# Reordering a DRAM scratch from partition-major to block-major

### What does this kernel compute?

```python
a = x @ Wa + ba
b = x @ Wb + bb
g = sigmoid(x @ Wg + bg)
update = einsum('jic,jkc->ikc', a, b)      # one product over j for each channel
y = x + (g * update) @ Wo + bo
out = layernorm(y) * gamma + beta
```

### Which lines change?

The axes b (block) and p (partition) of the scratch change places. Before, the 12 blocks of one partition, row tile and group lie side by side (12 KB); after, the 128 partitions of one block, row tile and group do (128 KB). The store's code stays as it is and follows the new layout; the load names three axes in place of two. Sizes, waits and order of all transfers are the same.

```diff
-    ab_scratch = ab_store[:, 0:group_values].rearrange("g (t p b f) -> g t p b f", t=ROW_TILES, p=P, b=AB_BLOCKS)
+    ab_scratch = ab_store[:, 0:group_values].rearrange("g (t b p f) -> g t p b f", t=ROW_TILES, p=P, b=AB_BLOCKS)
...
             def load_part(part):
                 group, tile = divmod(part, ROW_TILES)
-                sp.dma_start(c.ring[part % RING][:, :, :, :].rearrange("p b c i -> p (b c i)"),
-                             ab_scratch[group, tile].rearrange("p b f -> p (b f)")).then_inc(part_in[part % RING], 16)
+                sp.dma_start(c.ring[part % RING][:, :, :, :].rearrange("p b c i -> p b (c i)"),
+                             ab_scratch[group, tile]).then_inc(part_in[part % RING], 16)
```

### Where does the old version spend its time?

The page is one execution under the profiler, slowest core; times in us unless marked ns, Lnnn a source line. Parts: engine busy times, 40 slices in busy tenths (PEclk is TensorE's granted clock), DMA queues, the critical chain, the costliest instruction groups (busy, mean ns, idle before and its releaser), DMA issues.

```text
span 832.3 us, 14288 instructions; the slowest of 8 cores (815.5 to 832.3 us)
## 1 busy us (share of the span) xinstructions
PE 775.4 (93%) x5760; PEld 734.8 (88%) x5760; DVE 484.2 (58%) x1456; ACT 182.6 (22%) x394; POOL 142.6 (17%) x66
## 2 busy tenths in 40 slices
PE   4999999999999989999989999888969999999993
PEld 4999999998999989999989999888868788888882
DVE  1675686765776765767746731001000688888887
ACT  0000000000000000000000001000011499999996
POOL 0000000000000000000000000000000088888885
PEclk9899999999999999999999999999998999999998
DMA  7999999699997799996899999999997145555423
GB/s 186 313 273 335 325 286 321 204 280 329 323 306 251 227 268 326 316 310 207 249 298 312 284 278 331 342 340 344 346 342 276 52 152 204 203 197 191 170 102 152
DMA packets 84114, 219.56 MB, mean 264 GB/s; under 512 B 4816, under 2 KB 54992, under 8 KB 75984
## 3 DMA queue, kind: packets, MB, share of 16 engines
q1 hardware_dynamic: 82608, 218.12, 80.4%
q10 hardware_dynamic: 1440, 0.53, 0.5%
HBM read 151.52 MB, written 67.11 MB: 263 GB/s over the span
## 4 chain that ended last, share of the span: by engine, by line
PE 52%; DMA 24%; ACT 16%; DVE 4%; issue 3%; ACTq 0%; DVEq 0%
PE banks L406 32%; DMA ring<-ab_scratch 12%; PE banks L146 12%; ACT o_t L554 10%; DMA ab_scratch<-stage 9%; PE banks L449 6%; ACT x_t L540 5%; DMA x_piece<-in_x_cols 2%; DMA bias_ab<-in_L_conv_ba 1%; DVE resident L579 1%; ACT gate L537 1%; DVE stage L579 1%; DMA w_ab<-in_L_conv_Wb 1%; PE banks L435 1%; PE banks L489 1%
## 5 line engine op out<-in xcount | busy, mean ns | idle before, releaser
L406 PE MATMUL banks<-w_ab,x_piece 128*128 128x128 f32 x3072 | 368.1, 278 | 18.1 <-DMA w_ab<-in_L_conv_Wb 6.7
L406 PEld LDWEIGHTS banks<-w_ab,x_piece 128*128 128x128 f32 x3072 | 358.3, 195 | 19.6 <-DMA x_piece<-in_x_cols 7.6
L579 DVE TENSOR_TENSOR resident<-banks,bias_ab 128x512 f32<-128x512 f32 x192 | 132.2, 688 | 168.3 <-PE banks L406 78.8
L782 POOL TENSOR_TENSOR o_t<-o_t,gamma_b 128x1024 f32<-128x1024 f32 x30 | 71.0, 2365 | 678.8 <-ACT o_t L554 678.8
L449 PE MATMUL banks<-ring 128*128 128x256 f32 x512 | 133.8, 417 | 17.2 <-DMA ring<-ab_scratch 17.0
L449 PEld LDWEIGHTS banks<-ring 128*128 128x128 f32 x512 | 125.9, 335 | 25.1 <-DMA ring<-ab_scratch 23.5
L146 PE MATMUL banks<-resident 128*128 128x128 f32 x1024 | 132.8, 276 | 5.2 <-DVE u_all L161 3.5
L146 PEld LDWEIGHTS banks<-resident 128*128 128x128 f32 x1024 | 123.3, 192 | 7.0 <-DVE u_all L161 4.3
L525 ACT ACT_TABLE_LOAD x1 | 1.3, 1283 | 508.2 <-PE banks L449 508.2
L554 ACT ACTIVATE o_t<-banks,shift,scale 128x128 f32<-128x128 f32 x256 | 95.6, 459 | 1.3 <-DVE shift L704 1.2
L579 DVE TENSOR_TENSOR stage<-banks,bias_ab 128x512 f32<-128x512 f32 x128 | 86.9, 679 | 0.0
(11 more groups left out here) (28 smaller groups left out, 299.7 us busy)
## 6 DMA issues: line engine op xcount, KB each, us to landing
x_piece<-in_x_cols SPq DMA_DIRECT2D x160, 512.0 KB, 11.0
ab_scratch<-stage SPq DMA_DIRECT2D x48, 1024.0 KB, 11.1
ring<-ab_scratch SPq DMA_DIRECT2D x32, 1536.0 KB, 19.0
x_t<-in_x_tokens SPq DMA_DIRECT2D x16, 1024.0 KB, 6.0
out_dram<-o_t SPq DMA_DIRECT2D x15, 1024.0 KB, 3.9
out_dram<-o_t SPq DMA_DIRECT2D x4, 256.0 KB, 2.3
w_ab<-in_L_conv_Wb ACTq DMA_DIRECT2D x1, 64.0 KB, 5.9
bias_ab<-in_L_conv_bb ACTq DMA_DIRECT2D x1, 64.0 KB, 9.3
```

Of the source, the lines that this page charges most:

```text
L406: last = nc.tensor.matmul(c.ps_ab[:, step % PSUM_SLOTS, i, :], c.x_piece[:, (piece + 1) % X_SLOTS, i, :], c.w_ab[:, P:2 * P] if is_b else ...
L579: return nc.vector.tensor_tensor(out, products_of, bias, ALU.add)
L782: nc.gpsimd.tensor_tensor(tiles, tiles, by_row(c.gamma_b, rows), ALU.mult).then_inc(scaled, 1)
```

### How fast was the old version?

| | |
|---|---|
| time, median of 2 runs | 836.77 us (833.06 to 840.48) |
| the profiled execution's own time | 834.23 us |
| its span on the slowest core (core 6) | 832.3 us |
| spans of all cores | 815.5 to 832.3 us |
| TensorE matmul busy | 775.4 us (93%) |
| VectorE, ScalarE, GpSimd busy | 58%, 22%, 17% |
| DMA packets, bytes | 84,114, 219.56 MB |
| packets under 2 KB, under 8 KB | 54,992, 75,984 |
| HBM read, written | 151.52 MB, 67.11 MB |

### Did it help?

Run time went up by 3.8%.

The changed kernel takes 869.44 us (median of 11 runs) against 839.33 us (median of 10 runs in the same rounds). The ratio is 1.038, with a 95% interval of 1.034 to 1.043: slower, by 0.038 x 839 = some 32 us.

The account below looks back on a forecast made before the run. TensorE's work was taken to bound the first stage and the loads the second. Loads at +8 us, less 3 us for stores landing sooner, gave 842 us, range 824 to 864.

Parts of the forecast that it names:

- the second stage is paced by the loads: From 482 to 644 us, TensorE multiplies 32 parts read back; loads set the pace, 4.68 us a part, 4.15 us work.
- 1 KB packets would cost the loads only a few per cent: Loads of the second stage: memory rather than the engines holds them, so 0.3 us for each of 27 parts, +8 us.
- large writes that seemed to run near 490 GB/s: Stores' landing times: 768 KB more cost 1.6 us, about 490 GB/s, so the engines are not at their own limit.
- the way to be slower: Second-stage loads at near 290 GB/s take 5.42 us a part, +21 us, 858 us; slower overall had chance 0.33.
- the mixed stretch of the first stage: From 20 to 67 us: 296 GB/s at a DMA share of 0.92, a third of its bytes in 1 KB stores.
- the stores lie mostly off the path: First stage, 20 to about 480 us: TensorE waits little for stores; ordered writes land sooner and give 3 us back.

### Why was the prediction wrong?

The main cause of the measured loss is the price of a packet: a load of 1 KB packets moves 278 to 305 GB/s where 12 KB packets move 340 to 344, with the DMA engines as good as full in both (a share of 0.95 or more), and in the stage that the loads pace this costs 20 to 26 us. The change took 869 us against 839 (1.038, 1.034 to 1.043). It was forecast at 842 us, within 2%, with a range up to 864.

- That the second stage is paced by the loads and takes any loss in them whole: right. TensorE's wait for the loads went from 17.0 to 36.3 us on the slowest cores, the stage from 158 to 184 us, and nothing behind it gave any of this back.
- That 1 KB packets would cost the loads only a few per cent, 0.3 us for each part (one load of 1.5 MB) and 8 us in all: this is the step that failed. It rested on large writes that seemed to run near 490 GB/s, from which it followed that memory, not the engines, holds the loads at 341 GB/s, so that most of a packet's overhead would hide. It does not hide. The 490 GB/s came from the difference of two median landing times, 3.9 us for 1,024 KB and 2.3 us for 256 KB on one core; over the cores of the same profile the second reads 2.3 to 3.2 us, and 4.4 us on the changed kernel's slowest core, so it was no price. With 1 KB, 2 KB and 12 KB packets an engine took 57, 103 and 577 ns a packet, which fits 9 ns for each packet and 47 ns for each KB at these three sizes. A part has 96 packets for each engine in place of 8: 88 x 9 ns = 0.8 us, over 27 parts 21 us. With the new load alone and the old store order the kernel took 1.021, 1.029 and 1.026 of the time before, and the second stage 178 to 179 us, 20 us more. The Trainium skill, "DMA: Bandwidth & Descriptors", in the section "Why small descriptors are slow (HBM only)", names a fixed overhead per packet inside the engine among the causes. A fixed cost per packet is what these rates show, though which part of the engine or of the memory spends the 9 ns they do not tell. The Trainium skill also gives, in the section "Specifications" of "DMA: Bandwidth & Descriptors", 512 B and more as enough for line rate. Here 1 KB packets ran at 0.82 to 0.89 of 341 GB/s, and the measurement decides.
- That the way to be slower was a rate near 290 GB/s, +21 us and 858 us: this was read rightly from the mixed stretch of the first stage, in rate and in microseconds, and was priced as the unlikelier case. Two readings spoke on the same question, 296 GB/s at a share of 0.92 in a stretch with 1 KB packets, and 490 GB/s for large writes; the first held packets of the size in question, and should have weighed more. That it met the second stage's loss so closely is in part luck: the 1 KB packets of that stretch were written, not read, and the first stage's loss is not in that sum.
- The address pitch, which the prediction did not speak of: it does not matter here. The same 1 KB packets read side by side, inside each partition's 12 KB, ran at 289 GB/s on the slowest core and made the stage 178 us long, as with the 128 KB pitch. 2 KB packets at twice the pitch ran faster, at 317.
- That the stores lie mostly off the path and, with their writes in order, would land sooner and give 3 us back: the sign was wrong. A store still sends 1 KB pieces, and with the new order it landed later (median 13.3 against 11.1 us on the slowest cores). VectorE waited 59 to 78 us for stores before and 73 to 105 us after, and in the chain of work that ended last (slowest core) the stores went from 9% to 20% of the span. Over five profiles with each order, the first stage ended some 8 us later with the new one, and the two groups do not overlap. In the change's own profile it was 12 us; in three profiles with the new store order alone it was 2 to 5 us against the kernel before. These are profiles; the time of the kernel with the new store order alone has no interval. Why pieces written into 128 KB runs are slower was not tried and stays open.

The terms add up as 20 to 26 us in the second stage and about 8 us in the first, against some 32 us measured. In the change's own profile the second stage was 6 us longer than with the new load alone; a repeat of the change had it at 180 us, 2 us longer, so most of the 6 us reads as the spread of single executions.

### What carries over to other kernels?

When a transfer that sets the pace is cut into smaller packets, price the packets from a stretch of the same kernel that already moves packets of that size, and add the price to each; do not let it hide behind a limit that was inferred from another kind of transfer. A layout in DRAM has two sides, and the side on the critical path should get the long packets: here TensorE waited 17 us for the loads before the change and 7 us for VectorE's stage tile, which hangs on the stores, so the stores had the more slack, though not enough to take a later landing for nothing. A longer run on one side does not make longer packets by itself: a store into 128 KB runs still went out in pieces of 1 KB, as before (49,152 of the 54,992 packets under 2 KB), and only the order of its writes changed.

### What did the hardware show beyond that?

The issue of a load on SP's queue took 0.32 us (median) with 128 packets and 5.15 us with 1,536, close to the 5.4 us that such a load takes at 291 GB/s. The share of the DMA engines in that stretch was 0.96 to 1.00 over the cores of the changed kernel, so this reads as an engine queue that was full and held SP back, not as the limit itself. Two runs bear on it: an issue of 768 packets took 2.3 to 2.5 us where the packets had 1 KB and 3.7 to 4.6 us where they had 2 KB (medians by core), so the time does not go by the number of packets; and had only the number of packets handed out set the pace, 2 KB packets would have run at 341 GB/s again and not at 317 to 323. It was not tested alone. What it did change is that SP stands still for longer before it comes to the transfers behind, here the first x tiles of the third stage, which were in time.
